# Transformer layer with expert routing on one core: another order for the end of attention, and an expert that begins on half of its tokens

**Trace summary.** One profiled execution on the slowest core, in us unless ns is written; L12 is line 12 of the kernel. 1 busy time (PEld: TensorE's weight loads), 2 busy tenths in 40 slices (PEclk: granted clock), 3 DMA queues, 4 the chain that ended last, 5 costly groups with the idle time before them and its releaser, 6 DMA issues.

```text
span 466.7 us, 9558 instructions
## 1 busy us (share of the span) xinstructions
PE 391.6 (84%) x3366; PEld 307.4 (66%) x3366; DVE 334.7 (72%) x876; ACT 204.7 (44%) x341; POOL 225.4 (48%) x231
## 2 busy tenths in 40 slices
PE   3696979999799899989989999896228999999981
PEld 0553748777577586767767778675107888888871
DVE  6573685999698698789879979867734656666640
ACT  1664335644545543554544572314105444444520
POOL 4223151553642480481473372442464788788454
PEclk9599899999899989989989999997558999999997
DMA  8102204006204404402510601546147688888343
GB/s 251 66 0 83 79 0 132 15 7 204 74 2 143 138 2 144 130 8 95 152 33 31 194 13 40 177 145 217 49 133 232 146 212 204 189 212 183 35 44 46
DMA packets 40340, 49.70 MB, mean 106 GB/s; under 512 B 5881, under 2 KB 32506, under 8 KB 40306
## 3 DMA queue, kind: packets, MB, share of 16 engines
q1 hardware_dynamic: 33138, 36.55, 24.8%
q0 software_dynamic: 7168, 12.72, 14.0%
HBM read 31.84 MB, written 17.42 MB: 106 GB/s over the span
## 4 chain that ended last, share of the span: by engine, by line
PE 39%; DVE 20%; issue 16%; POOL 8%; DMA 8%; ACT 4%; SPq 3%; POOLq 1%; DVEq 0%; ACTq 0%
DVE sT L1554 6%; PE bank L1345 4%; PE quad L1345 3%; PE bank L1347 3%; PE bank L1346 3%; PE quad L1347 3%; PE quad L1346 3%; PE quad L1085 3%; PE bank L1010 2%; PE bank L1117 2%; DMA rden_rows<-rden_flat 2%; DMA out<-x 2%; PE bank L1145 2%; DVE kcum L1520 2%; SPq L443 2%
## 5 line engine op out<-in xcount | busy, mean ns | idle before, releaser
L1554 DVE TENSOR_TENSOR sT<-quad,causal 128x1024 f32<-128x1024 f32 x64 | 74.6, 1206 | 1.6 <-PE quad L1085 1.6
L685 POOL DMA_INDIRECT out<-x,tok_i x32 | 52.6, 1643 | 25.2 <-DVE x L1859 18.5
L595 POOL TENSOR_TENSOR x<-x_sb,bo_g 128x1024 f32<-128x1024 f32 x8 | 18.9, 2363 | 76.2 <-DMA out<-x 76.0
L1085 PE MATMUL quad<-q_bd,kT 32*128 32x256 f32 x512 | 42.7, 403 | 6.9 <-DVE sT L1554 5.4
L1145 PE MATMUL bank<-wog,oT 128*128 128x256 f32 x128 | 36.2, 407 | 10.3 <-DVE oT L1544 10.3
L1345 PE MATMUL bank<-w_hi,in_hi 128*128 128x256 f32 x128 | 37.0, 289 | 6.2 <-DVE in_lo L1844 6.2
L674 POOL DMA_INDIRECT xg<-token_rows,tok_i x32 | 32.9, 1027 | 19.0 <-issue 9.1
L924 ACT ACTIVATE in_hi<-quad 128x512 fp32r<-128x512 f32 x32 | 19.1, 598 | 51.2 <-PE quad L1347 51.2
L1117 PE MATMUL bank<-sT,v_pad 128*32 128x128 f32 x1024 | 41.4, 281 | 0.0
L1844 DVE SCALAR_TENSOR_TENSOR in_lo<-quad,in_hi 128x512 fp32r<-128x512 f32 x32 | 22.1, 692 | 22.8 <-ACT in_hi L924 22.8
L1085 PEld LDWEIGHTS quad<-q_bd,kT 32*128 32x128 f32 x512 | 26.8, 184 | 15.3 <-DVE sT L1554 8.1
(11 more groups left out here) (219 smaller groups left out, 1016.9 us busy)
## 6 DMA issues: line engine op xcount, KB each, us to landing
token_rows<-h SPq DMA_DIRECT2D x8, 528.0 KB, 3.6
x_sb<-x SPq DMA_DIRECT2D x8, 512.0 KB, 3.7
token_rows<-mod_all SPq DMA_DIRECT2D x8, 512.0 KB, 4.8
out<-x SPq DMA_DIRECT2D x8, 512.0 KB, 5.1
w_sb<-w1T SPq DMA_DIRECT2D x8, 512.0 KB, 4.5
w_sb<-w2T SPq DMA_DIRECT2D x8, 512.0 KB, 4.7
rden<-rden_rows SPq DMA_DIRECT2D x56, 64.0 KB, 2.3
mod_all<-mod_rows SPq DMA_DIRECT2D x8, 384.0 KB, 4.1
```

What stands on the lines that cost most here:

```text
L685: gp.indirect_dma_start(out=out_rows, out_offset=bass.IndirectOffsetOnAxis(ap=tok_i[:, 1, at:at + 1], axis=0), in_=y_sb[q][:, t, :], in_of ...
L1085: last = mm(quad[:, r, k * 2 * P:(k + 1) * 2 * P].rearrange("p (s i) -> p s i", s=2), kT[b.p][at, k, tok(t)], q_bd[b.p][at, k, :, tok(t)], ...
L1554: v.tensor_tensor(sT[t % 2][:, 8 * a:8 * (a + 1), :].rearrange("p (r s) i -> p r (s i)", s=2), quad[:, 2 * a:2 * a + 2, :].rearrange("p r ...
```

**Timings so far.**

| | us |
|---|---|
| median of 3 runs | 469.27 |
| lowest, highest | 468.74, 469.97 |
| the profiled execution | 468.47 |
| its span in the trace | 466.7 |
| PE busy | 391.6 (84%) |
| DVE busy | 334.7 (72%) |
| POOL busy | 225.4 (48%) |
| ACT busy | 204.7 (44%) |
| chain that ended last | PE 39%, DVE 20%, "issue" 16%, POOL 8%, DMA 8% |

**Computes.**

```python
h = layernorm(x) * (1 + ca) + sa
q, k, v = phi(h @ Wq.T + bq), phi(h @ Wk.T + bk), h @ Wv.T + bv      # 16 heads of 16
for chunk of 128 tokens:                                             # causal linear attention
    num = mask(q_i @ k_i.T) @ v_i + q_i @ S
    out = num / sum(q_i * (cumsum(k_i) + z))
    S, z = S + k_i.T @ v_i, z + sum(k_i)
x = x + ga * (out @ Wo.T + bo)
h = layernorm(x) * (1 + cb) + sb
w = softmax over the top 2 of (h @ embeddings.T)                     # 8 experts
# an expert keeps the first 512 of its tokens, counted over all 4096 in order
x[token] += gb * w * (relu(h[token] @ first.T) @ second.T)           # for each expert's list
```

**Change tried.** It touches every engine in the tail, and expert 0:

- **Scores and first mask of batch 7** move from the tail into the last step, on PE ahead of the list product of batch 5, on DVE ahead of `keep_carry` and `route_lists` of batch 5, which go into the tail.
- **The tail's order** is rewritten on PE and DVE; `turn_rden` comes behind the scores of tile 1; the last numerator comes behind the logits of r; the choice of experts of r comes ahead of the last residual.
- **POOL** computes the gate weights first, and the rows h of batch 7 in two parts (three tiles, one tile) into a buffer of their own; SP writes rows and weights of batch 7 with two DMAs, the weights from a tile of their own (8 numbers per token).
- **Lists**: the products of r and a are summed in one bank, and DVE adds that sum to `lists` once. The logits of a lie in `kv_bank`, its counts in `o_bank`.
- **Expert 0**: rows are turned into two banks per half of the tokens. `up` runs on the first 256 tokens when two tiles are there, and then on the other 256.
- `gap` is taken ahead of the index searches, in every batch; in `route_choose` one wait on the chain itself is dropped and `wsum` stands ahead of the one-hot codes.

New semaphores and the tile `weights_end` are left out of the diff.

```diff
...
+h_end = qT[0][:, :, :].rearrange("p k i -> p (k i)").rearrange("p (t d) -> p t d", d=D)
...
-END_LOGITS = quad[:, 3, 2 * P:2 * P + TILES * EXPERTS]
+END_LOGITS = kv_bank[:, 0:TILES * EXPERTS]
...
 def count_bank(b):
-    return ring[1] if in_tail(b) else COUNT_BANK
+    return o_bank if is_last(b) else ring[1] if in_tail(b) else COUNT_BANK
...
 def tok(t):
...
+def half(n):
+    return slice(n * CAP // 2, (n + 1) * CAP // 2)
+def turned_half(k, n):
+    return bank[6 * n + k][:, 0:CAP // 2]
...
-        sp.wait_ge(S["row_on"], 2 * (a.n + 1))
-        rows_h(a)
+        sp.wait_ge(h_end_on, 4)
+        sp.dma_start(row_tiles[a.n, :, :, 0:ROW_W], h_end).then_inc(rows_out, 16)
+        sp.wait_ge(weights_end_on, 1)
+        sp.dma_start(row_tiles[a.n, :, :, ROW_W:ROW_G], weights_end[:, :, :]).then_inc(rows_out, 16)
...
         gp.wait_ge(S["rstd2_on"], before + 3)
         gp.tensor_tensor(shift2[:, at], negm2[:, at], rstd2[:, at], ALU.mult).then_inc(S["rstd2_on"], 1)
+    def row_h_end(b, at, before):
+
+        gp.wait_ge(S["xhat_on"], TILES * b.n + at.stop)
+        shape = [P, at.stop - at.start, D]
+        gp.tensor_tensor(h_end[:, at, :], xhat_end[:, at, :],
+                         mod_all[b.p][:, 1, :].unsqueeze(1).to_broadcast(shape), ALU.mult)\
+            .then_inc(h_end_on, 1)
+        gp.wait_ge(h_end_on, before + 1)
+        gp.tensor_tensor(h_end[:, at, :], h_end[:, at, :],
+                         mod_all[b.p][:, 0, :].unsqueeze(1).to_broadcast(shape), ALU.add)\
+            .then_inc(h_end_on, 1)
+
     def tail(a, r):
+        gate_weights(a)
         x_and_bias(a)
         norm2(r)
-        gate_weights(a)
         row_h(r, xhat)
         norm2_tiles(a, slice(0, TILES - 1), 4 * a.n)
         norm2_tiles(a, slice(TILES - 1, TILES), 4 * a.n + 4)
-        row_h(a, xhat_end)
+        gp.wait_ge(mod_in[a.p], 16 * (a.h + 1))
+        row_h_end(a, slice(0, TILES - 1), 0)
+        row_h_end(a, slice(TILES - 1, TILES), 2)
     steps(gp, step, tail)
...
-    wait(gp, rows_out, 32 * BATCH - 16)
+    wait(gp, rows_out, 32 * BATCH)
...
+    def first_rows():
+        for n in range(2):
+            if n == 0:
+                act.wait_ge(first_turned, 1)
+            for k in range(KH):
+                if n == 1:
+                    act.wait_ge(S["gT_mm"], k + 1)
+                act.activation(x_hi[0][:, k, half(n)], turned_half(k, n), ACT.Copy)\
+                    .then_inc(S["x_hi_on"] if n else first_hi_on, 1)
+        act.activation(aside[0][:, :, :], xg[0][:, :, ROW_W:ROW], ACT.Copy).then_inc(S["aside_on"], 1)
...
-    turn_rows(0, 0)
+    first_rows()
...
-                      in_list[:, c, :, :].rearrange("p a l -> p (a l)"), start=(c == 0),
-                      stop=(c == 2 * TILES - 1))
+                      in_list[:, c, :, :].rearrange("p a l -> p (a l)"),
+                      start=(c == 0 and not is_last(b)),
+                      stop=(c == 2 * TILES - 1 and (is_last(b) or not in_tail(b))))
...
             front_kt(front, 1)
         if attend:
             numerator(attend, 3)
+        if is_last(front):
+            scores(front, 0)
         if route:
             pe.wait_ge(S["v_on"], 4 * front.n + 4)
             route_lists(route)
     def tail(a, r):
-        scores(a, 0)
-        turn_rden(a)
         out_project(r, 3)
         update_state(a, 0)
         scores(a, 1)
+        turn_rden(a)
         update_state(a, 1)
         numerator(a, 0)
         scores(a, 2)
+        out_project(a, 0)
         numerator(a, 1)
-        out_project(a, 0)
-        update_state(a, 2)
         scores(a, 3)
-        numerator(a, 2)
-        out_project(a, 1)
         wait(pe, rden_all, KH)
         route_h(r, RH_ORDER[0])
-        numerator(a, 3)
+        out_project(a, 1)
+        numerator(a, 2)
         pe.wait_ge(S["h2T_on"], KH * r.n + 1)
         route_h(r, RH_ORDER[1])
+        update_state(a, 2)
         out_project(a, 2)
         route_logits(r)
+        numerator(a, 3)
         out_project(a, 3)
+        turn_tile(a, 0)
         pe.wait_ge(S["logits_on"], r.n + 1)
         route_counts(r)
-        for t in range(TILES - 1):
-            turn_tile(a, t)
-        for t in range(TILES - 1):
+        turn_tile(a, 1)
+        turn_tile(a, 2)
+        logits_tile(a, 0)
+        turn_tile(a, 3)
+        for t in range(1, TILES):
             logits_tile(a, t)
-        turn_tile(a, TILES - 1)
-        logits_tile(a, TILES - 1)
+
+        pe.wait_ge(S["slot_on"], r.n + 1)
         route_lists(r)
-        wait(pe, S["lists_on"], BATCH - 1)
         route_counts(a)
         route_lists(a)
...
-    wait(pe, S["lists_on"], BATCH)
-    turn_rows(0, 0)
-    up(0, 0)
+    def first_up():
+        def turn(t):
+            pe.wait_ge(gathered[0][t], 16)
+            for k in range(KH):
+                last = nc.tensor.transpose(turned_half(k, t // 2)[:, tok(t % 2)], xg[0][:, t, k * P:(k + 1) * P],
+                                           ident[:, :])
+                if t == SLOT_TILES - 1:
+                    last.then_inc(S["gT_mm"], 1)
+            return last
+        def up_half(i, n):
+            cols = slice(i * P, (i + 1) * P)
+            for k in range(KH):
+                last = product(bank[2 + i][:, half(n)], (w1_hi[0][:, k, cols], w1_lo[0][:, k, cols]),
+                               (x_hi[0][:, k, half(n)], x_lo[0][:, k, half(n)]), k == 0, k == KH - 1)
+            return last
+        turn(0)
+        turn(1).then_inc(first_turned, 1)
+        pe.wait_ge(S["w_lo_on"], 1)
+        turn(2)
+        pe.wait_ge(first_lo_on, KH)
+        for i in range(IB):
+            if i == 2:
+                turn(3)
+            up_half(i, 0)
+        pe.wait_ge(S["x_lo_on"], KH)
+        for i in range(IB):
+            up_half(i, 1).then_inc(S["m1_mm"], 1)
+    wait(pe, S["lists_on"], BATCH - 1)
+    first_up()
...
+        v.tensor_tensor(gap[:, :], top[:, :, 1], top[:, :, 0], ALU.subtract).then_inc(S["gap_on"], 1)
...
-        v.tensor_tensor(gap[:, :], top[:, :, 1], top[:, :, 0], ALU.subtract).then_inc(S["gap_on"], 1)
...
     def route_choose(b, mark):
...
-        mark(v.tensor_copy(top_f[:, :, :], top_i[:, :, 0:2]))
+        mark(v.tensor_copy(top_f[:, :, :], top_i[:, :, 0:2]), sync=False)
+        dve.wait_ge(S["e2_on"], b.n + 1)
+        mark(v.tensor_scalar(wsum[:, :], e2[:, :], 1.0, None, ALU.add))
...
-        dve.wait_ge(S["e2_on"], b.n + 1)
-        mark(v.tensor_scalar(wsum[:, :], e2[:, :], 1.0, None, ALU.add))
...
     def route_weights(b, mark):
...
+        if is_last(b):
+            v.tensor_tensor(weights_end[:, :, :], weighted[:, 0, :, :], weighted[:, 1, :, :], ALU.add)\
+                .then_inc(weights_end_on, 1)
+            return
...
             route_places(route, mark)
         if attend:
             normalise(attend, 3)
+        if is_last(front):
+            mask(front, 0)
         if route:
-            keep_carry(route)
-            route_lists(route)
+            if not is_last(front):
+                keep_carry(route)
+            if not is_last(front):
+                route_lists(route)
         if route:
             assert done[0] == SMALL, done
     def tail(a, r):
-        mask(a, 0)
+        before = batch(r.h - 1, 1)
         residual(r, 3)
-        mean2(r)
+        route_lists(before)
         keep_state(a, 0)
         mask(a, 1)
+        mean2(r)
         normalise(a, 0)
         keep_state(a, 1)
         mask(a, 2)
+        residual(a, 0)
         normalise(a, 1)
-        residual(a, 0)
+        mask(a, 3)
+        residual(a, 1)
+        normalise(a, 2)
         keep_state(a, 2)
-        mask(a, 3)
-        normalise(a, 2)
-        residual(a, 1)
-        normalise(a, 3)
         residual(a, 2)
         for t in range(TILES - 1):
             mean2_tile(a, t)
+        keep_carry(before)
         keep_logits(r)
         route_top(r)
+        normalise(a, 3)
+        done, mark = chain(r)
+        route_choose(r, mark)
         residual(a, 3)
         mean2_tile(a, TILES - 1)
-        for b in (r, a):
-            if b is a:
-                keep_logits(b)
-                route_top(b)
-            done, mark = chain(b)
-            route_choose(b, mark)
-            route_weights(b, mark)
-            route_slots(b, mark)
-            route_places(b, mark)
-            assert done[0] == SMALL, done
-            if b is r:
-                keep_carry(b)
-            route_lists(b)
+        route_weights(r, mark)
+        route_slots(r, mark)
+        keep_carry(r)
+        route_places(r, mark)
+        assert done[0] == SMALL, done
+        keep_logits(a)
+        route_top(a)
+        done, mark = chain(a)
+        route_choose(a, mark)
+        route_weights(a, mark)
+        route_slots(a, mark)
+
+        dve.wait_ge(S["list_mm"], r.n + 1)
+        route_places(a, mark)
+        assert done[0] == SMALL, done
+        route_lists(a)
     steps(dve, step, tail)
-    dve.wait_ge(S["lists_on"], BATCH)
+    dve.wait_ge(S["lists_on"], BATCH - 1)
```

(6 more changed lines are left out.)

3 lines of the change are left out of this document (added).

**After the run.** New time over old: 0.9875, so faster.

The changed kernel takes **463.46 us**, the median of 4 runs (462.33 to 464.27), against 469.0 (468.62 to 469.97) for the kernel before on the same chip: a ratio of 0.9875, 95% interval 0.9832 to 0.9919. That is 5.5 us or 1.2% faster. The profiled execution took 464.27 us, with a span of 462.5. Medians in this document are of all timed runs; the ratios and their intervals leave out the slow ones, those more than 1.5% above the fastest of the same kernel.

What follows compares the result with a forecast made beforehand. PE was taken to bound the last batch's attention, DVE's serial chain of small instructions the routing. Lists 2.7 us sooner plus expert 0 in halves 2.8 make 5.5, from 469.27 to 463.8 us; range 460.2 to 467.0.

Steps and rivals of the forecast that it cites:

- First mask: Start of the tail: batch 7's tile 0 scores go ahead of PE's list product, so they start 1.30 us sooner.
- Logits of r: Batch 6's logits on PE, now ahead of the last numerator: DVE copies them 3.5 us sooner, at 313.5.
- Last residual and slots: DVE behind the last normalisation: residual from 318.26 only to 317.2, batch 6's slots from 321.06 to 318.7.
- POOL's pieces: Batch 7's rows on POOL in four pieces, 4.69 us in all, from 319.9, beside DVE's work on batch 6.
- r done: End of batch 6's routing on DVE: 323.3 undisturbed; beside POOL 327.5, taken near the upper end, 328.0.
- From r done to the lists: DVE's routing of batch 7: 8.5 us in place of 10.25, since POOL no longer holds "gap" for 1.75.
- Lists: Completion of the token lists on DVE: at 336.0 against 338.71, 2.7 us sooner.
- Two DMAs: SP's row and weight writes for batch 7: cost nothing, the 32-byte write landing by 334.7 under list work.
- Halves: Expert 0 in two token halves: products at 3.35, "down" at 12.5 behind the first transposes, 2.8 us sooner.
- rivals 2 and 4: Expert 0: halves give nothing, 467.0, chance 0.14; or clock stays at 1.2 GHz throughout, slower, 472.8, chance 0.04.
- Rival 3: Attention ends no sooner, POOL's 4.7 us stand in full series, halves give nothing: 469.3, chance 0.05.
- Rival 1: POOL's rows cost DVE nothing, batch 7's logits bound the routing: 9.1 us sooner, 460.2, chance 0.17.

Runs made afterwards that it cites:

- no_pool_rows: The changed kernel with POOL's four row instructions of batch 7 left out and plain normalised rows written instead: 460.19 us, ratio 0.9806 to the kernel before.
- rows_late: The changed kernel with POOL's four row instructions held until the place rows of batch 6 are written: 463.4 us, ratio 0.9892 to the kernel before.
- rows_early: The changed kernel with POOL making two tiles of batch 7's rows ahead of the last residual, the other two after their norm: 463.93 us, ratio 0.988.
- numerator_back: The changed kernel with the last numerator ahead of batch 6's logits on PE, and DVE's normalisation, residual and choice in the old order: 463.21 us, ratio 0.9859.

**Why the prediction was right.**

Forecast 463.8 us, measured 463.46; 5.5 us sooner forecast and 5.5 measured between the medians. The mechanism was right part by part, but that the total fits to 0.3 us is in part luck: the tail itself gained 6.55, so a term was too small, and the interval of the ratio (3.8 to 7.9 us of 469.0) covers both. The same kernel measured again gave 3.0 to 6.4 us by its interval. Whether the change costs something in the loop, where it moves `gap` and `wsum` in every batch, no run shows by itself. Point by point, in times from the origin (the forecast's clock times less 294.46):

- **First mask**, 0.54 forecast, 0.52 measured; the undoing costs 1.21 at the lists. As forecast.
- **Logits of r**, 19.04 forecast, 18.58 measured. Of the 3.96 gained, the numerator is 2.0 and the mask 1.2 by the two undoings; 0.7 is left for the smaller pieces, which were put at 0.2. No run took these apart.
- **Last residual and slots**, 22.74 and 24.24 forecast, 22.22 and 23.58 measured. That half a microsecond runs through the whole chain.
- **POOL's pieces**, from 25.44 forecast, 24.91 measured, 5.10 us long in place of 4.69, as the single-tile pieces did not shrink with their size (0.72 and 0.78 against 0.59).
- **r done**, 28.84 undisturbed and 33.04 beside POOL forecast; 28.14 and 32.06 measured. The loss was put at 4.2, near the upper bound, and is 3.92. The choice to go near that bound because the nearest row had one SBUF input was right: casts and tensor_scalar instructions are held as well as two-input ones. The Trainium skill, "SBUF — State Buffer", section "Who interferes with whom", says that whoever comes first has the shared ports for its whole instruction; the trace agrees on which forms are held, the cast by its 1.70 against 0.17, and carry and cast each end 0.03 us behind a piece of POOL's. The prediction read that as all work in series, 33.54, which did not come: the loss is 3.92 against POOL's 5.10, since DVE gets instructions through around the end of a piece (two of 0.16 us at 323.16 and 323.24).
- **From r done to the lists**, 8.5 forecast, 8.35 measured, with "gap" at 0.17 as forecast.
- **Lists**, 2.7 sooner forecast, 3.83 measured. This is the term of the sum that was mis-sized: 0.7 because r's chain ran earlier than forecast, 0.3 because POOL took less, 0.15 at the end.
- **Two DMAs**, forecast to land by 40.24; the issue line of the whole run is below. SP issued it at 331.48, so it landed at 333.3, or 36.8 from the origin, well ahead of the token numbers. Hidden, as forecast.

```profile
token_rows<-weights_end SPq DMA_DIRECT2D x1, 16.0 KB, 1.8
```

- **Halves**, products at 3.35 and "down" at 12.5 behind the first transposes forecast; 3.32 and 12.62 measured. The clock was up within expert 0 (granted 0.80 on average from 345.76 to 355.06), so that rivals 2 and 4 fall. The pitch fell behind 15 products of half width where 12 were forecast; in all profiles with the halves it fell behind 13 to 23, and "down" came 12.2 to 13.5 behind the transposes accordingly.
- **Rival 3** falls with the lists. Rival 1 is what no_pool_rows shows: with nothing lost the lists would be at 37.2, bound by the logits of a.

**What to carry to other kernels.**

When work of one engine is moved off its old place, look for what it will run beside: here POOL's 5 us, moved out of the way of "gap", held DVE for 3.9 us in the chain of r, and moving it again (rows_late, rows_early) only changed who was held, until half of it stood where DVE had a wait to spare (rows_early). If the first instruction behind a long wait starts late and the profile names nothing, look for a load of instructions among the DMAs just ahead of it, and shift that engine's code to see whether the delay goes with it. And compare two executions from a mark that both pass, when a stretch ahead of it scatters.

**What the runs showed of the hardware that was not expected.**

A load of 8 KB of instructions 2.0 to 2.1 us ahead of GpSimd's first gather goes with a delay of 2.2 to 2.5 us, in three profiles of three (in one of them with one wait moved), and with none in the same kernel shifted by 64 instructions. So here 64 instructions at the start of the program, 2.2 us in idle time, took a delay away at its end; how few would do, and whether the same happens on other engines, no run shows.

Beside POOL's products and additions of two tensors, DVE's held forms took up to ten times their free length (cast 1.70 against 0.17, bf16 addition 1.75 against 0.17, tensor_scalar to int32 1.54 against 0.18), while tensor_reduce kept its pace (0.22, in numerator_back between two that were held).
